# A graph attention layer on one core: a tile takes every fourth row of its group instead of 128 rows in sequence

## What was changed

A partition now holds four rows in sequence of x, of the residual and of the output, so tile `c` is rows 4p + c of the group. The columns of the mask words that are transposed have a step of four words, so that the neighbours of a tile match the new rows of `v`; the edge bytes in PSUM are read with a step of four bytes, so that the columns of `w` stand tile by tile. The number and the sizes of the instructions stay.

```diff
             def x_rows(X):
-                return xf[bass.ds(X * GR, GR), :].rearrange("(c p) d -> p c d", p=P)
+                return xf[bass.ds(X * GR, GR), :].rearrange("(p c) d -> p c d", p=P)
...
                         for i in range(TQ):
-                            t = c * TQ + i
                             mm = pe.transpose(ps_t[c % 2][:, i * P:(i + 1) * P],
-                                              mask[:, t * P:(t + 1) * P], ident[:])
+                                              mask[:, c * QC + i:(c + 1) * QC:TQ], ident[:])
...
-                    act.dma_start(outf[bass.ds(group * GR, GR), :].rearrange("(c p) d -> p c d", p=P),
+                    act.dma_start(outf[bass.ds(group * GR, GR), :].rearrange("(p c) d -> p c d", p=P),
                                   yb[:, slot]).then_inc(stored[slot], 16)
...
                         for j in range(TQ):
-                            last = nc.vector.scalar_tensor_tensor(out=w[:, 1 - gpar, c * TQ + j], in0=s1r[:, 1 - gpar],
-                                                                  scalar=cq[:, i, j:j + 1],
-                                                                  in1=edges[:, j * GR:(j + 1) * GR],
-                                                                  op0=ALU.max, op1=ALU.mult)
+                            last = nc.vector.scalar_tensor_tensor(
+                                out=w[:, 1 - gpar, c * TQ + j].rearrange("p (r q) -> p r q", r=R),
+                                in0=s1r[:, 1 - gpar].rearrange("p (r q) -> p r q", r=R), scalar=cq[:, i, j:j + 1],
+                                in1=edges[:, j * GR:(j + 1) * GR].rearrange("p (q r) -> p r q", r=R),
+                                op0=ALU.max, op1=ALU.mult)
```

## The computation

```python
# x (8, 2048, 256) float32, adj (8, 2048, 2048) int32, W (256, 256), a (512, 1)
Wh = einsum('bnd,od->bno', x, W)
s1, s2 = Wh @ a[:256, 0], Wh @ a[256:, 0]
e = leaky_relu(s1[:, :, None] + s2[:, None, :], negative_slope=0.2)
attention = softmax(where(adj > 0, e, -9e15), axis=-1)
out = layernorm(x + einsum('bij,bjd->bid', attention, Wh), axis=-1)
```

## Where the time went without the edit

| what | value |
|---|---|
| three executions, median | 907.68 us |
| the profiled execution's own time, and its span | 908.12 us, 906.3 us |
| TensorE matmul busy | 867.4 us, 96% |
| TensorE weight load busy | 765.9 us, 85% |
| VectorE busy | 770.4 us, 85% |
| ScalarE busy | 238.1 us, 26% |
| bytes moved | 194.74 MB, mean 215 GB/s, 141174 packets |
| share of 16 DMA engines, loads and stores | 72.8% and 6.4% |
| share of the chain that ended last | PE 93%, DVE 3%, DMA 3% |

### One profiled run, no edit

How to read it: one execution, slowest core, us unless ns; L and a number is a source line. 1 busy time by engine, 2 the same in 40 slices (tenths; PEclk the granted TensorE clock), 3 DMA queues, 4 the chain that set the end, 5 groups by cost and what they waited for, 6 DMA issues and landing times.

```text
span 906.3 us, 22685 instructions
## 1 busy us (share of the span) xinstructions
PE 867.4 (96%) x7696; PEld 765.9 (85%) x7696; DVE 770.4 (85%) x2005; ACT 238.1 (26%) x650; POOL 156.9 (17%) x582
## 2 busy tenths in 40 slices
PE   5479999999999999899999999989999999999996
PEld 4358888888888888788888888878888888888885
DVE  4398899898889989798989889889888998989962
ACT  4222222222223222223232222322222322211111
POOL 0002121121211112111112121112121111211111
PEclk9679999999999999999999999999999999999998
DMA  7399999877899987769887889977888997779600
GB/s 266 60 263 246 232 247 258 241 223 198 218 212 234 267 255 203 198 190 259 228 260 193 221 210 225 251 240 212 205 211 216 231 274 247 211 180 232 229 25 25
DMA packets 141174, 194.74 MB, mean 215 GB/s; under 512 B 21552, under 2 KB 71472, under 8 KB 141104
## 3 DMA queue, kind: packets, MB, share of 16 engines
q1 hardware_dynamic: 107312, 176.96, 72.8%
q10 hardware_dynamic: 33792, 16.85, 6.4%
HBM read 176.95 MB, written 16.84 MB: 214 GB/s over the span
## 4 chain that ended last, share of the span: by engine, by line
PE 93%; DVE 3%; DMA 3%; issue 1%; ACT 0%; DVEq 0%; POOL 0%; SPq 0%; POOLq 0%
PE acc L464 25%; PE acc L466 25%; PE acc L462 25%; PE ps_w L451 9%; PE ps_t L435 6%; PE ps_x L419 3%; DVE w L717 1%; DMA xg<-in_x 1%; DMA s_rows<-words 1%; DVE mask L689 0%; DMA a_sb<-in_L_gnn_a 0%; DVE v L726 0%; PE acc L409 0%; DVE xT L615 0%; DVE st L652 0%
## 5 line engine op out<-in xcount | busy, mean ns | idle before, releaser
L464 PE MATMUL acc<-v,w 128*128 128x257 f16 x2048 | 563.3, 275 | 0.0
L462 PE MATMUL acc<-v,w 128*128 128x257 f16 x2048 | 558.8, 273 | 0.0
L466 PE MATMUL acc<-v,w 128*128 128x257 f16 x2048 | 556.8, 272 | 0.0
L717 DVE SCALAR_TENSOR_TENSOR w<-s1r,cq,ps_t 128x512 f32<-128x512 f32 x512 | 348.4, 742 | 0.0
L462 PEld LDWEIGHTS acc<-v,w 128*128 128x128 f16 x2048 | 198.5, 97 | 30.5
L466 PEld LDWEIGHTS acc<-v,w 128*128 128x128 f16 x2048 | 202.0, 99 | 26.2
L464 PEld LDWEIGHTS acc<-v,w 128*128 128x128 f16 x2048 | 199.2, 97 | 25.9
L689 DVE TENSOR_SCALAR mask<-adj_q 128x2048 fp8e4<-128x2048 int32 x128 | 176.5, 1379 | 2.3 <-issue 2.3
L533 ACT ACTIVATE yb<-yb,nb,rs 128x256 f32<-128x256 f32 x128 | 76.9, 601 | 291.1 <-POOL nb L394 291.1
L549 ACT ACTIVATE xT<-ps_x 128x256 f16<-128x256 f32 x128 | 49.0, 383 | 320.5 <-PE ps_x L419 320.3
L615 DVE SCALAR_TENSOR_TENSOR xT<-ps_x,xT 128x256 f16<-128x256 f32 x129 | 54.5, 423 | 77.7 <-ACT xT L549 69.7
(11 more groups left out here) (52 smaller groups left out, 270.2 us busy)
## 6 DMA issues: line engine op xcount, KB each, us to landing
adj_q<-in_adj SPq DMA_DIRECT2D x128, 1024.0 KB, 9.8
xg<-in_x SPq DMA_DIRECT2D x33, 512.0 KB, 5.1
xr<-in_x SPq DMA_DIRECT2D x32, 512.0 KB, 12.3
out_y<-yb ACTq DMA_DIRECT2D x32, 512.0 KB, 9.1
s1r<-s_rows SPq DMA_DIRECT2D x32, 256.0 KB, 4.1
s_rows<-words ACTq DMA_DIRECT2D x32, 2.0 KB
w_sb<-in_L_gnn_W SPq DMA_DIRECT2D x1, 256.0 KB, 2.8
a_sb<-in_L_gnn_a SPq DMA_DIRECT2D x1, 2.0 KB, 2.5
```

Source lines behind the costliest of these rows:

```text
L462: mm = pe.matmul(out, w_half[:, gpar, t, HIGH, c * P:(c + 1) * P], v[:, par, t, HI, 0:DV], start=(t == 0), stop=False)
L464: mm = pe.matmul(out, w_half[:, gpar, t, HIGH, c * P:(c + 1) * P], v[:, par, t, LO, 0:DV], start=False, stop=False)
L466: mm = pe.matmul(out, w_half[:, gpar, t, LOW, c * P:(c + 1) * P], v[:, par, t, HI, 0:DV], start=False, stop=(t == NT - 1))
L717: last = nc.vector.scalar_tensor_tensor(out=w[:, 1 - gpar, c * TQ + j], in0=s1r[:, 1 - gpar], scalar=cq[:, i, j:j + 1], in1=edges[:, j * G ...
```

## Measured

Run time went up by 0.83%.

On one chip the changed kernel took 915.64 us (median of four executions, 914.87 to 916.13), the kernel before 907.07 us (four executions, 906.16 to 908.11). The ratio is 1.0083, with a 95% interval of 1.0067 to 1.0099.

The account below looks back on a forecast made before the run. The prediction took TensorE, without idle time from 70 us, to bound the kernel. Its sum was 907.7 us less 2.5 us for one x load while the pipeline fills, about 905 us, range 900 to 952 us.

Parts of the forecast that it names:

- cheaper packets: Steady steps from 70 us on: TensorE has no idle time, so longer transfer runs of x and output gain nothing.
- VectorE's read of the edge bytes: VectorE's 742 ns instruction, now with a step of four bytes: no change expected; free time would absorb about 0.18 us each.
- One x load while the pipeline fills: Before the pipeline is full: a 10.42 us load with a quarter of the runs gains up to 5 us, 2.5 counted.
- The strided load of the mask words: TensorE's mask transposes: step of 16 bytes halves load speed, about 80 ns for each of 512, 41 us; chance 0.35.
- the sum of 905 us: Whole kernel: 907.7 us less 2.5 us for one x load during pipeline filling, about 905 us.
- the slower case: Whole kernel: mask word loads at half speed add 41 us, giving 949 us; chance 0.35.
- The rule on 16-byte lines: TensorE's mask word loads: reads touching a new 16-byte line each time pay a penalty, by the skill; no row showed one.

## Review

### Why the prediction was wrong

The main cause, shown: the step with which TensorE reads the mask words. The kernel is bound by TensorE, with no idle time from 70 us to 900 us outside two stalls, and each of the 512 mask transposes now takes 120 instead of 110 ns of it. That is 0.044 us in each of 118 even steps, 5.2 us of the 8.1 us between the two traces. With this part of the change alone the kernel took 920.0 us against 912.01 (ratio 1.0103, interval 1.0065 to 1.0141) and showed the longer step; with everything but this part it took 910.45 us (0.9978, interval 0.9958 to 0.9997) and the step was back at 6.64 us.

- *In the steady steps cheaper packets gain nothing.* Right. The packets fell by a quarter, and with the transposes contiguous the step stayed at 6.64 us.
- *VectorE's read of the edge bytes with a step of four bytes costs nothing.* Right: 742 ns for 512 elements before and after.
- *One x load while the pipeline fills gets up to 5 us shorter; 2.5 us were counted.* Wrong. Where that load took 10.42 us in the chain of the kernel before, it took 12.67 us after, as the same chain of the changed kernel shows:

```profile
27.96 12.67 DMA xg<-in_x
40.77 0.66 PE ps_x L419 x2
```

  Two traces alone would not settle it, since this load varies from one execution to the next. In the six traces with runs of 1 KB it took 9.69 to 13.46 us, in the two with runs of 4 KB 12.67 and 12.84 us, so a quarter of the runs did not make it quicker. TensorE reaches its even steps 0.26 us earlier, not 2.5 us, and that too is within the scatter: in two traces of the kernel before they begin at 65.57 and 66.30 us. What holds this load was not tried.
- *The strided load of the mask words halves its speed, at 80 ns for each transpose and 41 us in all, with a chance of 0.35; the sum of 905 us has nothing for it.* This is the step that failed. The sum left the term out, and its size in the slower case has no row behind it: half the speed would be 142 ns more for a load of 142 ns, not 80. The load did slow by about half (142 to 207 ns, 65 ns more), yet only 10 to 11 ns of that reached the pitch of a transpose, the time from one to the next in a row. Loads overlap each other and the matmuls: in the timeline the loads of four transposes span 0.56 us after against 0.47 us before, while four separate loads of 207 ns would take 0.83 us. Why it is 10 ns and not more was not tried. With the mis-sized term put right, 0.044 us times 118 steps, the sum gets +5 us instead of nothing, and the forecast would have been slower. That 915.6 us lies within the stated 900 to 952 us is no merit of the sum: the range reached that far for a cost of 41 us that did not come.
- *The rule on 16-byte lines.* The Trainium skill ("SBUF — State Buffer", section "Door 1: The DMA port swizzle") says that reads run at full bandwidth as long as two of them hit each 16-byte line, and that each access that crosses to a new line pays a penalty. At the step of 16 bytes the trace agrees that there is a penalty (207 ns against 142). At a step of 8 bytes two words come from each line and the load took 205 ns all the same; there the measurement differs from the rule and decides. The same skill ("TensorE: Matmul & The Clock Gate", section "Back-to-back issue gap") says that the spacing of matmuls is set by load and matmul together; the transposes done eight in a row agree, with 120 ns each where the load is strided and 110 ns where it is not.

The other 3.5 us between the two traces are two steps of 8.44 and 8.45 us instead of 6.69 and 6.70 behind stalls of the loop, with TensorE's granted clock at 0.57 over 4 us behind the first. The kernel before showed one such step (8.34 us) in a second trace, the changed kernel with contiguous transposes showed one of 8.73 us, and the kernel before with every contiguous transpose done twice had a fall of the clock behind both stalls. Over all eight traces, two stalls in each, the clock fell at 6 of 8 stalls in kernels with a strided read and at 4 of 8 without. So these falls are no proof of a cost of the change. Whether the change makes them more frequent stays open: the medians differ by 8.6 us, over the 5.2 us of the steps, and with the strided transposes alone the interval begins at 0.65%, 5.9 us, just over those 5.2 us.

### What to carry to other kernels

Longer DMA runs bought at the price of a strided operand are a bad trade where TensorE is the bound and DMA is not: ask on which engine the new step lands before asking what the transfers gain. A slower weight load is not priced by its own duration but by what it does to the pitch of load and matmul in a row; here 65 ns of load became 10 to 11 ns of pitch, times 512. Doing the same work twice in a row, with and without the step, measures that pitch. When an engine repeats a very even step, the starts of one group of instructions, subtracted in pairs, resolve 0.04 us in 6.6 and separate a steady cost from a few odd steps.

### What the runs showed of the hardware

- A float32 stationary operand of 128 columns with a step between them loads in 205 to 208 ns instead of 140 to 142, and a step of two words costs nearly as much as one of four: 0.038 against 0.044 us for four transposes. For f16 a step of two elements cost nothing (97 to 99 ns with it, 97 ns without).
- Behind a stall of TensorE of 2 to 3 us the granted clock sometimes falls to between 0.5 and 0.7 for about 4 us (about 1.7 us lost) and sometimes stays at 1.00, in the same kernel at the same place: in two traces of the kernel before, the step behind the first stall was 6.69 and 8.34 us.
